# Where the last batch's work for the first half of the tokens stands in an eight-batch cross-attention kernel

## The edit

The jobs of the last batch are laid out anew over its eight steps, and buffers are moved so that the new order is free of overlaps (the normalised rows go through phi_k, neg and two value tiles lie in the low half of a context buffer that step 3 leaves). In a step whose second job is a value product, the row of maxima is made inside that product, after its first three matmuls. On VectorE every step of the last batch finishes its own pair, where before the steps 0 to 2 left that to the step behind. GpSimd splits the gate's weight (VectorE did), and holds back its low half of a weight until four features are made.

```diff
@@ -134,8 +134,9 @@
         rows = late(TT * D).rearrange("p (t n) -> p t n", t=TT)
         lin = late(2 * D).rearrange("p (i n) -> p i n", i=2)
         assert at[0] <= kw
-        neg = late(2 * D, kw).rearrange("p (i n) -> p i n", i=2)
-        va = [late(VA) for _ in range(4)]
+        behind_ctx = ctx_lo[:, 1].rearrange("p k t -> p (k t)").bitcast(F32)
+        neg = behind_ctx[:, 0:2 * D].rearrange("p (i n) -> p i n", i=2)
+        va = [behind_ctx[:, 2 * D + i * VA:2 * D + (i + 1) * VA] for i in range(2)] + [late(VA, kw) for _ in range(2)]
         v_aug = [v.rearrange("p (c f) -> p c f", c=KD) for v in va]
         bd = late(4 * KD * (P + 4), 2 * kw).rearrange("p (b c f) -> p b c f", b=4, c=KD)
         phi_q = late(KD * TT * P).rearrange("p (c t) -> p c t", c=KD)
@@ -255,8 +256,9 @@
 
 
 
-        FINAL = {3: [("ot", 0), ("ot", 1)] + fillers(3) + [("wo", 0)], 4: [("wo", 1), ("zt", 0)],
-                 5: [("kk", 0), ("zt", 1), ("vv", 0)], 6: [("kk", 1), ("vv", 1)], 7: [("q2", 0), ("q2", 1)]}
+        FINAL = {0: fillers(0) + [("ot", 0), ("ot", 1)], 1: fillers(1) + [("wo", 0), ("wo", 1)],
+                 3: fillers(3) + [("zt", 0), ("zt", 1)], 4: [("kk", 0), ("vv", 0)], 5: [("kk", 1), ("vv", 1)],
+                 6: [("q2", 0)], 7: [("q2", 1)]}
         WITH_HI = ("k", "v", "ot", "zt")
 
         def jobs_of(g, final):
@@ -270,14 +272,9 @@
             jobs, pv = jobs_of(g, final), ("pv", g)
             if final and g == NP - 1:
                 return jobs + [pv]
-            if len(jobs) == 2:
-                return jobs[:1] + [TURN] + jobs[1:] + [ROW, pv, EXP]
-            if len(jobs) == 3:
-                return jobs[:1] + [TURN] + jobs[1:2] + [ROW] + jobs[2:] + [EXP, pv]
-            if len(jobs) == 4:
-                return jobs[:1] + [TURN] + jobs[1:2] + [ROW] + jobs[2:3] + [EXP] + jobs[3:] + [pv]
-            at = 3
-            return jobs[:at] + [TURN] + jobs[at:at + 1] + [ROW] + jobs[at + 1:at + 2] + [pv, EXP] + jobs[at + 2:]
+            if len(jobs) <= 2:
+                return jobs[:1] + [TURN] + jobs[1:] + [ROW, EXP, pv]
+            return jobs[:1] + [TURN] + jobs[1:2] + [ROW] + jobs[2:3] + [EXP] + jobs[3:] + [pv]
 
         def order_of(g, final):
 
@@ -304,9 +301,9 @@
             dve.wait_ge(ln_step, 3 * n + 2)
             nc.vector.tensor_scalar(veps[:, t:t + 1], mv[:, t, 1:2], EPS, None, ALU.add).then_inc(ln_step, 1)
 
-        def norm_rows(dve, t, n):
+        def norm_rows(dve, t, n, dst=rows):
             dve.wait_ge(rstd_ok, n + 1)
-            nc.vector.tensor_scalar(xn[:, t, :], xs[:, t, :], mv[:, t, 0:1], rstd[:, t:t + 1],
+            nc.vector.tensor_scalar(dst[:, t, :], xs[:, t, :], mv[:, t, 0:1], rstd[:, t:t + 1],
                                     ALU.subtract, ALU.mult).then_inc(xn_ok, 1)
 
         def zt_low(t, bank):
@@ -314,11 +311,13 @@
             return nc.vector.tensor_tensor(zt_lo[:, :, s], bank.rearrange("p (k t) -> p k t", k=KD), zt_hi[:, :, s],
                                            ALU.subtract)
 
-        def split_mm(dst, lhs, rhs, first=True, last=True):
+        def split_mm(dst, lhs, rhs, first=True, last=True, between=None):
 
             n = len(lhs) * 3
             i = 0
             for (lh, ll), (rh, rl) in zip(lhs, rhs):
+                if between and i == 3:
+                    between()
                 for a, b in P3:
                     mm = nc.tensor.matmul(dst, (lh, ll)[a], (rh, rl)[b],
                                           start=first and i == 0, stop=last and i == n - 1)
@@ -435,6 +434,13 @@
             nc.gpsimd.tensor_tensor(rstd[:, t:t + 1], veps[:, t:t + 1], half[:], ALU.pow).then_inc(rstd_ok, 1)
 
         def tail_pool(pool):
+            pool.wait_ge(wg_in, 16)
+            nc.gpsimd.tensor_scalar(wg_raw, wg_raw, WS, None, ALU.mult).then_inc(wg_ok, 1)
+            pool.wait_ge(wg_ok, 1)
+            nc.gpsimd.tensor_scalar(wg_hl[:, 0], wg_raw, 1.0, None, ALU.mult).then_inc(wg_ok, 1)
+            pool.wait_ge(wg_ok, 2)
+            nc.gpsimd.tensor_tensor(wg_hl[:, 1], wg_raw, wg_hl[:, 0], ALU.subtract).then_inc(wg_ok, 1)
+            pool.wait_ge(phi_ok, 4)
             scaled_lo(pool, SPLIT)
             for n in (TT + 2, TT + 3):
                 norm_rstd(pool, n)
@@ -654,6 +660,8 @@
             for m in range(4, 8):
                 feature_exp(act, m)
             scale_stage(act, SPLIT + 2)
+            act.wait_ge(phi_ok, 8)
+            act.wait_ge(kv_full, 4)
             scaled_hi(act, SPLIT + 2)
             for t in 2 * list(range(TT)):
                 act.wait_ge(zt_full, n + 1)
@@ -724,17 +732,20 @@
                 if i == 0:
                     dve.wait_ge(key_row_in, 16)
                 linear_rows(i, src).then_inc(ring_free, 1)
-                dve.wait_ge(ring_free, done)
+            elif kind == "vv":
+                dve.wait_ge(ring_free, after_final(("kk", i)))
                 minimum(i)
-            elif kind == "vv":
                 values(i, src).then_inc(ring_free, 1)
             else:
                 dve.wait_ge(phi_ok, i + 1)
                 linear_columns(2 + i, i, src).then_inc(ring_free, 1)
-                dve.wait_ge(ring_free, done)
-                minimum(2 + i)
+                if i == 0:
+                    dve.wait_ge(ring_free, done)
+                    minimum(2)
 
         def tail_vector(dve):
+            dve.wait_ge(ring_free, after_final(("q2", 1)))
+            minimum(3)
             for t in (2, 3):
                 d = nc.vector.memset(v_aug[t][:, :, P:P + 1], 1.0)
             d.then_inc(ones_ok, 1)
@@ -1021,7 +1032,8 @@
 
             def batch(i, par, final=False, wb=None):
                 for g in range(NP):
-                    if final and g == 4:
+                    if final and g == 2:
+                        norm_rstd(pool, TT)
                         norm_rstd(pool, TT + 1)
                     if g < KC and not final:
                         split_lo(pool, g, 1 - par, i * KC + (KC + g + 1))
@@ -1029,8 +1041,6 @@
                         pair_low(pool, i * NP + (g + 2))
                     if wb == B - 2 and 3 <= g < 3 + TT:
                         add_bias(pool, rowb[:, 0, :], g - 3)
-                    if final and g == 3:
-                        norm_rstd(pool, TT)
 
             for i in range(B - 2):
                 batch(i, i % 2)
@@ -1146,10 +1156,12 @@
                         pair_scores(pe, i + 1, 0)
                     if g == 4 and not final:
                         pe.wait_ge(ctx_lo_ok, i * KC + 2 * KC - 1)
-                    for job in plan_of(g, final):
+                    plan = plan_of(g, final)
+                    for at_job, job in enumerate(plan):
+                        within = job[0] == "vv" and ROW in plan[at_job + 1:at_job + 2]
                         if job == TURN:
                             turn_maxima(pe, i * NP + (g + 2))
-                        elif job == ROW:
+                        elif job == ROW and plan[at_job - 1][0] != "vv":
                             maxima_row(pe, i * NP + (g + 2))
                         if job in (TURN, ROW, EXP):
                             continue
@@ -1296,17 +1309,16 @@
                             act.wait_ge(ring_full, n0 + (n + 1))
                             hi_job(job, n % RING).then_inc(hi_ok, 1)
                         n += 1
-                        if m == 1 and i + g > 0:
+                        if m == (1 if g < 6 or not final else 0) and i + g > 0:
                             normalise(act, i * NP + g)
                         if m == 0 and g < KC and not final:
                             ctx_high(act, g, 1 - par, i * 16 + 32)
-                        if final and m == 0 and g >= 4:
-                            if g == 5:
-                                scale_stage(act, SPLIT)
-                            elif g == 7:
-                                scaled_hi(act, SPLIT)
-                    for m in {5: [0], 6: [1], 7: [2, 3]}.get(g, ()) if final else ():
-                        feature_exp(act, m)
+                        if final and m == 1 and g == 5:
+                            scale_stage(act, SPLIT)
+                        if final and g == NP - 1 and m == 0:
+                            scaled_hi(act, SPLIT)
+                    if final and g >= 4:
+                        feature_exp(act, g - 4)
 
             for i in range(B - 2):
                 batch(i, i % 2, False)
@@ -1411,23 +1423,20 @@
                 n0, h0 = i * PER_B + PRE, i * PER_B_HI + PRE
                 n = h = 0
                 for g in range(NP):
-                    if final and g in (4, 5):
-                        norm_rows(dve, g - 4, TT + g - 4)
                     if not (final and g == NP - 1):
                         tile_maxima(dve, i * NP + (g + 2))
-                    if final and g in (5, 6):
-                        nc.vector.memset(v_aug[g - 5][:, :, P:P + 1], 1.0).then_inc(ones_ok, 1)
+                    if final and g in (4, 5):
```

(36 more changed lines are left out.)

## What the kernel has to compute

```python
x = x + xattn(layernorm(x), ctx, ...)     # q, k, v products, softmax, out @ Wo.T + bo
x = x + attn(layernorm(x), ...)           # Q = elu(x@Wq2.T+bq2)+1, K likewise, V; K^T V per batch and head,
                                          # out = Q (K^T V) / (Q . sum K), then @ Wo2.T + bo2
x = x + ffn(layernorm(x), ...)            # top-2 gate over 8 experts
```

## Baseline

| what | value |
|---|---|
| time, median of 3 (range) | 785.12 us (780.81 to 785.5) |
| the profiled execution: time, span | 783.34 us, 781.2 us |
| mean granted TensorE clock | 0.976 |
| busy share of the span | PE 94%, PEld 70%, DVE 73%, ACT 61%, POOL 41% |
| chain that ended last, by engine | PE 80%, DVE 8%, ACT 4%, DMA queue 3%, issue 3% |
| tile maxima / subtraction of a pair, VectorE | 1.89 us / 1.89 us |
| exponentials / cast to the high half, ScalarE | 1.59 us / 1.58 us |
| low half of a pair, GpSimd | 3.35 us |

### One profiled run, no edit

The page is one execution under the profiler, slowest core; times in us unless marked ns, Lnnn a source line. Parts: engine busy times, 40 slices in busy tenths (PEclk is TensorE's granted clock), DMA queues, the critical chain, the costliest instruction groups (busy, mean ns, idle before and its releaser), DMA issues.

```text
span 781.2 us, 18099 instructions
## 1 busy us (share of the span) xinstructions
PE 733.0 (94%) x7532; PEld 546.6 (70%) x7532; DVE 566.6 (73%) x897; ACT 479.3 (61%) x727; POOL 322.5 (41%) x117
## 2 busy tenths in 40 slices
PE   4989999999999999999999999898878679999998
PEld 2677788788888888888888878677754446644443
DVE  6456777777787787877877787778887875875542
ACT  4456778877877787787688778667765333120110
POOL 2315635733753673474466357454332532200000
PEclk9999999999999999999999999999997978999999
DMA  8432473363346236334623644633541021102211
GB/s 319 141 91 55 94 217 70 70 185 90 84 97 203 65 72 200 91 77 99 190 65 76 208 96 103 180 69 108 136 122 62 1 71 51 56 1 73 93 49 54
DMA packets 40702, 81.72 MB, mean 105 GB/s; under 512 B 21544, under 2 KB 21672, under 8 KB 38832
## 3 DMA queue, kind: packets, MB, share of 16 engines
q1 hardware_dynamic: 40624, 80.61, 37.6%
HBM read 38.33 MB, written 1.05 MB: 50 GB/s over the span
## 4 chain that ended last, share of the span: by engine, by line
PE 80%; DVE 8%; ACT 4%; SPq 3%; issue 3%; DMA 2%; POOL 1%; ACTq 0%; DVEq 0%; POOLq 0%
PE banks L323 61%; PE banks L1070 5%; PE banks L1090 5%; DVE probs L1349 2%; PE banks L1078 2%; PE banks L1083 2%; PE banks L1105 2%; SPq L357 1%; SPq L346 1%; PE banks L531 1%; ACT pp L1225 1%; DMA kv_mem<-kst 1%; DVE kv_mem L309 1%; ACT kv_mem L1188 1%; DVE tile_mx L1337 1%
## 5 line engine op out<-in xcount | busy, mean ns | idle before, releaser
L1005 POOL TENSOR_TENSOR pp<-probs,pp 124x1664 f16<-124x1664 f32 x64 | 214.1, 3345 | 296.6 <-ACT pp L1225 296.6
L323 PE MATMUL banks<-wkv_hi,ctx_hi 128*124 128x256 f16 (+1 forms) x624 | 172.6, 277 | 0.5 <-DVE kv_mem L1330 0.5
L323 PE MATMUL banks<-wkv_hi,ctx_lo 128*124 128x256 f16 (+1 forms) x624 | 170.9, 274 | 0.0
L323 PE MATMUL banks<-wkv_lo,ctx_hi 128*124 128x256 f16 (+1 forms) x624 | 170.8, 274 | 0.0
L1337 DVE TENSOR_REDUCE tile_mx<-banks 124x128 f32<-124x1664 f32 x64 | 121.0, 1891 | 57.8 <-PE banks L1070 57.8
L1349 DVE TENSOR_TENSOR probs<-banks,mx_row 124x1664 f32<-124x1664 f32 x64 | 121.0, 1890 | 21.3 <-ACT mx_row L1216 19.5
L323 PE MATMUL banks<-ctx_hi,wkv_hi 128*128 128x403 f16 x384 | 129.2, 336 | 0.0
L323 PE MATMUL banks<-ctx_hi,wkv_lo 128*128 128x403 f16 x384 | 129.0, 336 | 0.0
L323 PE MATMUL banks<-ctx_lo,wkv_hi 128*128 128x403 f16 x384 | 128.9, 336 | 0.0
L1229 ACT ACTIVATE probs<-probs 124x1664 f32<-124x1664 f32 x64 | 101.8, 1591 | 25.3 <-DVE probs L1349 21.1
L1225 ACT CAST pp<-probs 124x1664 f16<-124x1664 f32 x64 | 100.9, 1577 | 0.1
(11 more groups left out here) (157 smaller groups left out, 1082.5 us busy)
## 6 DMA issues: line engine op xcount, KB each, us to landing
ctx_raw<-in_ctxt SPq DMA_DIRECT2D x24, 806.0 KB, 6.4
kv_mem<-kst SPq DMA_DIRECT2D x192, 100.8 KB, 2.2
kv_mem<-zt_hi SPq DMA_DIRECT2D x128, 100.8 KB, 2.2
ctx_raw<-in_we SPq DMA_DIRECT2D x8, 1024.0 KB, 4.8
kv_mem<-zt_lo SPq DMA_DIRECT2D x64, 100.8 KB, 2.2
q<-q_all SPq DMA_DIRECT2D x96, 16.0 KB, 1.9
xs<-in_x SPq DMA_DIRECT2D x4, 256.0 KB, 5.2
kv_mem<-in_wq SPq DMA_DIRECT2D x1, 1024.0 KB, 7.2
```

The source lines that it names most:

```text
L323: mm = nc.tensor.matmul(dst, (lh, ll)[a], (rh, rl)[b], start=first and i == 0, stop=last and i == n - 1)
L1005: nc.gpsimd.tensor_tensor(p_lo, pair_of(n), p_hi, ALU.subtract).then_inc(p_lo_ok, 1)
```

## Measured

The edit saved 0.56% of the run time.

The changed kernel takes 779.27 us (median of 20 runs, 776.64 to 781.86) against 783.67 us before (20 runs, 780.81 to 785.5): 0.9944 of the time, 95% interval 0.9931 to 0.9958, or 4.4 us. The profiled execution took 779.53 us, its span is 777.4 us, and the mean granted clock 0.974. Busy shares hardly move: PE 94%, DVE 72%, ACT 62%, POOL 42%.

A forecast was written before the change was run, and what follows sets the result against it. The kernel was taken as bound by TensorE while keys and values are projected, and by waits in steps 4 to 7 of the last batch. 6.5 us added against about 13.5 removed gave 7 us: 778 us, range 772 to 783.5.

The forecast's parts named there:

- Output products, normalising and turning cost nearly their full length in steps 0 to 2: Last batch, steps 0 to 2: two output products at about 2.6 us, two turnings and VectorE's share add about 6.5 us.
- two waits: Steps 4 and 5: TensorE's waits of 2.76 us for tile maxima and 2.93 us for a subtraction go, 5.7 us.
- slow clock: Steps 4 and 5: most of the stretch at a granted clock of 0.58 goes, about 3 us.
- step 3, which was to lose as much work as it gained: Last batch, step 3: loses as much moved work as it gains; its VectorE load falls by about 1 us.
- Steps 6 and 7 are thin: Length set by the chain from maxima to GpSimd's low half: about 8 and 9.5 us, against 8.85 and 14.15 before.
- 4.6 us come back in step 7: Of TensorE's 5.34 us wait before the tail's first turning, some 4.6 return, as GpSimd's weight half waits for the features.
- The tail keeps its length: Tail after the last batch: length unchanged, as GpSimd's next weight half still meets the last normalising.
- the feared outcome: VectorE sets steps 0 to 2, thin steps lower the tail's clock: 793 us; slower by over 1% had chance 0.05.

## Looking back

### Why the prediction was right in its direction and too large

The main cause of the gain: in step 7 of the last batch VectorE no longer stands behind GpSimd's weight half before it finishes the last pair of heads. Before, a feature operation of 0.68 us took 4.56 us there, because GpSimd was making the low half of a weight (4.26 us), and the last pair's finishing, the normalising and the tail's first turning all came behind it. Step 7 fell from 14.15 to 10.06 us, 4.09 us in the profiled executions, where the median fell by 4.4. With GpSimd's wait as the only change to the old kernel, step 7 was 10.27 us, and the time on one chip 780.51 us against 780.61 for the whole change and 784.59 before; with the new order kept and step 7's order put back, the time was 782.83 us against 782.89 (ratio 0.9995, 0.9977 to 1.0013). So the new order of steps 0 to 6 by itself is worth nothing that could be measured.

The prediction was 778 us, a fall of about 7 us from the 785.12 us of three runs; it came to 779.27 us, inside the range of 772 to 783.5. That the two times lie only 1.3 us apart is in part luck: the kernel before measured 783.67 us over 20 runs, and the fall was 4.4 us. Its steps, one by one:

- *Output products, normalising and turning cost nearly their full length in steps 0 to 2, about 6.5 us.* Right: 5.98 us. TensorE's busy time there grew by 6.02 us (26.00 to 32.02) and its idle time stayed at 3.9, so the moved work filled none of it.
- *Steps 4 and 5 lose two waits (5.7 us) and most of a slow clock (3 us).* This is the term that was mis-sized. The waits and the slow clock did go, but the two steps together fell by only 4.96 us, and step 3, which was to lose as much work as it gained, by 1.39 (an output product and two turnings left it, and two turnings came in). Both waits lay in step 4, and they were written off as if that step's own work stayed the same. It did not: an output product and a turning left it, a key and a value product of full length came in, and TensorE was busy 7.61 us there after 5.96. And other waits came in place of these: TensorE's idle time fell from 5.69 to 1.35 us in step 4, but it grew in step 3 (0.57 to 2.03, behind the tile maxima) and in steps 0, 5 and 6. Over steps 0 to 6 together it was busy 62.09 of 73.74 us before and 62.17 of 73.12 after (with one query product more in them), so its idle time fell by 0.70 us where 5.7 had been booked.
- *Steps 6 and 7 are thin, about 8 and 9.5 us.* Near: 8.60 and 10.06 us. In step 6 TensorE was busy only 5.69 us, yet the step is longer than step 5, which took 8.43 with 7.66 busy. Its idle time was spent on the chain: 1.46 us for the tile maxima, 0.38 for the pair's maximum, 0.67 for GpSimd's low half and 0.41 for the subtraction. In step 7 it waited 2.18 us for the low half.
- *4.6 us come back in step 7, because GpSimd's weight half waits for the features.* The size was near (4.09) and the collision was named rightly, but the reason was half of it. With the wait taken out of the changed kernel the turning still came on time (621.11 us against 621.48), since there the held-up minimum stands behind the last pair and not ahead of it. What the wait adds in the new order is small: without it the minimum took 3.36 us in place of 0.40 and the tail's second normalising came 0.65 us later after the turning, while the profiled spans were level (777.6 and 777.4 us). The times were 780.61 us against 782.89, 0.9975, where the full change had 0.9944 and, measured again, 780.61 us against 784.59, 0.9955; that the wait is worth more here than the trace says is not shown.
- *The tail keeps its length.* Nearly: 155.29 us before and 155.92 after in the profiled executions. It was 155.3 to 155.6 us in all three traces with the old order and 155.9 to 156.5 in all four with the new, so the tail takes back what steps 0 to 6 gain. The collision of the last normalising with GpSimd's next weight half is unchanged: the normalising took 4.27 us both times.

The sum by the steps is then 5.98 added against 6.35, 0.25 and 4.09 removed, 4.7 us up to the turning, where the prediction had 7. (Its own terms for what is removed, 5.7, 3, 0.85 and 4.65, add to 14.2 and not to 13.5.) Of the feared outcome, 793 us with VectorE setting steps 0 to 2 and a lower clock in the tail, only a trace came: steps 0 to 2 grew by what was forecast; the clock did fall in the thin steps (0.83 and 0.67 in steps 6 and 7, from 1.00 and 0.87), where TensorE waits for the chain anyway, and in the first 13 us of the tail it was 0.71 after 0.75.

Of VectorE's hold-up the Trainium skill, in "SBUF — State Buffer", section "Who interferes with whom", says that a VectorE instruction with two inputs in SBUF contends with a GpSimd instruction that reads SBUF, and that one with at most one SBUF input, outside its two-port modes, does not; among the operations that can enter those modes it names tensor_scalar. The traces agree: the feature, with two inputs in SBUF, took 4.56 us under GpSimd and 0.68 free; the minimum, a tensor_scalar from SBUF to SBUF, 3.36 and 0.40; a pair of linear operations that read a PSUM bank took 0.88 us both under GpSimd and free.

Two things stay open. The wait alone measured 0.9977 (0.9963 to 0.9991) the first time and 0.9949 (0.9931 to 0.9966) the second, so its worth on the median lies between about 2 and 4 us, although both traces show step 7 at 10.27 us; the kernel with the wait took 781.01 and 780.51 us, and why the kernel before measured 782.89 and 784.59 beside it is not known. And the new order of steps 0 to 6 may be worth up to 1.8 us by the interval above: its step table says 0.62 us, the longer tail 0.6 us back, and the times cannot tell that from nothing.

### What to carry to other kernels

Look at the operations that take several times their usual length before moving work about: here one line that holds back GpSimd's weight half was worth as much as laying out a whole batch anew. An operation that can be held up by another engine belongs behind the one that the critical path waits for: put there, a minimum held up for 3.36 us moved the work behind it by 0.65 us. When work is moved into a wait, count TensorE's idle time over the whole stretch: here 4.3 us of it went from one step and most came back in others.

### What the runs showed of the hardware

In these traces the granted clock fell behind some waits of TensorE, but not in every execution. Step 3 of the same order, with the same wait of 2.03 us for the tile maxima in it, took 11.23 us at a clock of 1.00 in the changed kernel and 12.87 us at 0.87 (a mean of stretches at 2.4 and at 1.2 GHz) in the one with step 7 put back, whose program differs only from step 6 on. The line of the first stands with the steps of the changed kernel above; that of the second, in the same columns:

```profile
572.72:585.59 12.87, 10.84 (x114) 8.19 (x110) 7.94 (x14) 7.37 (x13) 3.34 (x1) 0.87 0.01 1
```

In two executions of one and the same kernel, the old order with GpSimd's wait, the tail's stretch from the second normalising to the next key product's first operation on VectorE took 12.17 us at 0.72 and 10.62 us at 0.84:

```profile
635.28:647.45 12.17, 8.11 (x36) 4.86 (x35) 8.49 (x18) 1.17 (x2) 8.93 (x5) 0.72 0.27 90
```

```profile
633.79:644.41 10.62, 6.56 (x36) 4.29 (x35) 8.49 (x17) 1.17 (x2) 8.94 (x5) 0.84 0.27 99
```

Such a drop is 1.55 to 1.64 us, and single times of one kernel spread over 5 us (776.64 to 781.86 us). Differences of 1 or 2 us between two kernels are therefore read here from their steps, and a step or a stretch is compared only after a look at its clock.
